# Decay arguments of two batches made on TensorE, later weight loads, key stacks on a second queue, and a new order of the mixers

**Profiler page.** The page is one execution under the profiler, slowest core; times in us unless marked ns, Lnnn a source line. Parts: engine busy times, 40 slices in busy tenths (PEclk is TensorE's granted clock), DMA queues, the critical chain, the costliest instruction groups (busy, mean ns, idle before and its releaser), DMA issues. The chain is left out here.

```text
span 533.6 us, 10144 instructions; the slowest of 8 cores (527.2 to 533.6 us)
## 1 busy us (share of the span) xinstructions
PE 420.4 (79%) x3557; PEld 247.8 (46%) x3557; DVE 339.6 (64%) x902; ACT 253.6 (48%) x495; POOL 211.5 (40%) x257
## 2 busy tenths in 40 slices
PE   4404667676999999999999499899988988978871
PEld 2202334333344434434434388778866744554341
DVE  0302678898978666787872359999896359245522
ACT  0108767666565656766667134343441255402510
POOL 3037777893323022022101139988889040010000
PEclk9856778779799999999999699999997999999887
DMA  6285665564611121322200090111111000100000
GB/s 172 66 254 145 179 184 156 162 187 140 194 34 42 60 60 42 101 71 67 65 2 2 13 278 21 41 39 57 44 41 51 0 12 2 46 1 0 2 2 11
DMA packets 37537, 40.64 MB, mean 76 GB/s; under 512 B 4100, under 2 KB 30838, under 8 KB 37102
## 3 DMA queue, kind: packets, MB, share of 16 engines
q1 hardware_dynamic: 36686, 37.73, 24.8%
q10 hardware_dynamic: 800, 2.26, 1.3%
HBM read 33.21 MB, written 6.69 MB: 75 GB/s over the span
## 5 line engine op out<-in xcount | busy, mean ns | idle before, releaser
L1059 ACT ACTIVATE m_E<-m_Sc 128x1024 f32<-128x1024 f32 x64 | 62.1, 1024 | 22.8 <-PE m_Sc L1356 22.7
L428 PE MATMUL c_L<-held_c_phi,c_xT 128*128 128x128 f32 x512 | 62.3, 275 | 0.7 <-ACT c_xT L304 0.7
L428 PEld LDWEIGHTS c_L<-held_c_phi,c_xT 128*128 128x128 f32 x512 | 61.0, 192 | 3.5 <-ACT c_xT L304 1.1
L325 ACT ACTIVATE c_E<-c_L 128x1024 f32<-128x1024 f32 x32 | 32.8, 1025 | 50.2 <-PE c_L L437 48.2
L1170 DVE CUSTOM_DVE_ANT_0 m_masked_out<-m_ring,m_maskq 128x256 bf16<-128x256 f32 x128 | 45.8, 420 | 13.6 <-PE m_ring L1321 13.6
L1166 DVE TENSOR_REDUCE m_mx<-m_ring 128x2 f32<-128x512 f32 x64 | 40.7, 683 | 13.9 <-PE m_ring L1328 13.1
L362 DVE TENSOR_REDUCE c_M<-c_L 128x128 bf16<-128x1024 f32 x32 | 38.7, 1209 | 15.1 <-PE c_L L428 15.1
L284 POOL TENSOR_TENSOR c_half_sum<-c_E 128x512 f32<-128x512 f32 x32 | 40.6, 1268 | 15.7 <-ACT c_E L325 14.0
L1004 ACT ACTIVATE m_W<-m_W,m_bs 128x128 f32<-128x128 f32 (+1 forms) x128 | 45.9, 444 | 0.0
L922 POOL TENSOR_TENSOR m_W<-m_W,m_future 128x1024 f32<-128x1024 f32 x16 | 37.7, 2365 | 8.4 <-DMA m_W<-gates_g_dram 8.4
L1096 DVE SCALAR_TENSOR_TENSOR m_W<-m_Sc,m_W 128x1024 f32<-128x1024 f32 x16 | 19.6, 1223 | 30.2 <-PE m_Sc L1240 29.0
(11 more groups left out here) (321 smaller groups left out, 855.1 us busy)
## 6 DMA issues: line engine op xcount, KB each, us to landing
m_W<-gates_g_dram SPq DMA_DIRECT2D x8, 1024.0 KB, 6.0
m_b_parts<-m_bparts SPq DMA_DIRECT2D x16, 256.0 KB, 3.7
c_We<-in_c_W SPq DMA_DIRECT2D x16, 256.0 KB, 2.9
m_bq<-m_b_parts SPq DMA_DIRECT2D x32, 96.0 KB
m_bk<-m_b_parts SPq DMA_DIRECT2D x32, 96.0 KB
m_a_parts<-m_aparts SPq DMA_DIRECT2D x32, 64.0 KB, 2.2
m_aq<-m_a_parts SPq DMA_DIRECT2D x32, 48.0 KB
m_ak<-m_a_parts SPq DMA_DIRECT2D x32, 48.0 KB
```

Source lines behind the costliest of these rows:

```text
L325: act.activation(E[:, u % KEPT], L[:, u % RING], ACT.Exp).then_inc(exp_done, 1)
L428: mm = pe.matmul(L[:, u % RING, b, :], xT[:, b, tt * P:(tt + 1) * P], phi[:, c * P:(c + 1) * P], start=b % 4 == 0, stop=True, skip_group_c ...
L1059: act.activation(E[:, (2 * g + kt) % 4, :, :], Sc[:, i, :].rearrange("p (j q) -> p j q", j=GJ), ACT.Exp, scale=SCALE).then_inc(pair_free[i ...
```

**Timings so far.**

| | us |
|---|---|
| median of 3 runs (range) | 536.37 (533.44 to 536.64) |
| profiled execution: its own time, and the span of its slowest core | 535.36, 533.6 |
| first scores of mixer a on TensorE | 45.24 |
| first exponentials of mixer b on ScalarE | 147.2 |
| last work of the mixers, on VectorE | 302.4 |

**Reference program.**

```python
x = layernorm(x + L0_attn(x))             # "a": mLSTM mixer, 8 heads   <- the change acts here
x = layernorm(x + L0_xattn(x, ctx, mask)) # "b": cross attention, 16 heads   <- and here
x = layernorm(x + L0_ffn(x))              # soft mixture of 64 experts
x = layernorm(x + L1_attn(x))
x = layernorm(x + L1_xattn(x, ctx))
x = layernorm(x + L1_ffn(x))

# L0_attn is a recurrence over the tokens, per head:
m_new = max(f_t + m, i_t)
C = exp(f_t + m - m_new) * C + exp(i_t - m_new) * outer(k_t, v_t)
n = exp(f_t + m - m_new) * n + exp(i_t - m_new) * k_t
h_t = (q_t*scale @ C) / (max(abs(q_t*scale @ n), exp(-m_new)) + 1e-6)
```

**Modification.** For batches 0 and 1, TensorE writes the decay argument into PSUM: the row of g is selected and spread over 128 partitions by a matmul with a broadcast column of the identity, and `future`, rounded to bf16 by GpSimd once, is added to the diagonal block by a second matmul. ScalarE reads it there. These batches no longer load W from HBM and GpSimd no longer adds to it. Three of mixer a's remaining weights, the loads of mixer b's weights and masks, and x itself are now issued by pieces of the order instead of ahead of it or early in it. The key stacks of batch 0, of both mixers, are issued by ScalarE's queue, and SyncE keeps the query stacks. VectorE's making of the masks becomes a piece of its own ("g.make") and comes after the gate scan. All values of `STARTS` and `PACE` are new, so the order of all pieces is.

```diff
 
 
 STARTS = {
-    "g.masks0": 0, "g.project0": 113.7, "g.scan0": 198.6, "a.qk0": 644.9, "a.split1": 698.4, "a.split0": 724.8,
...
-    "b.load0": 2613.6, "b.values3": 2668.7, "b.by_token0": 2709.1, "b.turn_out0": 2754.5, "b.residual0": 2815.5,
-    "b.output0": 2918.2, "b.mrow0": 3121.2, "b.apply0": 3171,
+    "g.weights0": 0, "g.project0": 412.7, "a.qk0": 428.8, "g.scan0": 433.5, "g.turn0": 438.9, "a.split1": 471.6,
+    "a.split0": 489.9, "g.make0": 528.4, "a.split2": 529.6, "a.causal0": 559.6, "a.arg0": 609.4, "a.causal1": 639.9,
+    "a.arg1": 667.1, "a.decay0": 681.7, "a.arg2": 694.3, "a.scores0": 724.3, "a.decay1": 724.3, "g.store0": 733.9,
+    "a.load_k0": 737.3, "a.decay2": 740.7, "a.scores1": 759.4, "a.values0": 770.3, "a.scores2": 787,
+    "g.masks0": 788.9, "a.outputs0": 857, "a.by_token0": 896.5, "a.scale0": 941, "a.head_norm0": 961.4,
+    "a.gates0": 979.5, "a.turn0": 1028.3, "a.result0": 1083.6, "a.store0": 1114, "a.load0": 1176.5,
+    "a.apply0": 1196.7, "b.k0": 1234.8, "b.x_turn0": 1263.3, "b.q0": 1300.5, "b.split0": 1329.6, "g.x0": 1332.2,
+    "b.split1": 1356.5, "b.split2": 1399.7, "b.load_k0": 1622.9, "b.value0": 1665.8, "b.max0": 1668.1,
+    "g.context0": 1680.5, "b.max1": 1705.1, "b.max2": 1732, "b.max3": 1794.8, "b.max4": 1831.7, "b.max5": 1841.3,
+    "b.max6": 1904.9, "b.store0": 1927.4, "b.max7": 1932, "b.max_row0": 1976.6, "b.load0": 2096.7, "b.key0": 2150.9,
+    "b.key1": 2159.7, "b.values0": 2170.2, "b.key2": 2247.3, "b.values1": 2287.3, "b.key3": 2330.5,
+    "b.values2": 2362.5, "b.values3": 2395.4, "b.by_token0": 2481, "b.turn_out0": 2493.4, "b.residual0": 2549.1,
+    "b.mrow0": 2554.5, "b.output0": 2582.4, "b.apply0": 2821.3,
 }
-PACE = {"a": (0, 194.9, 366.8, 545.7, 747.3, 1018.4, 1182, 1358.6),
-        "b": (0, 306.4, 665.3, 1007.5, 1357.8, 1706.1, 2055.1, 2406.3), "g": (0,)}
+PACE = {"a": (0, 261.7, 400.3, 581.7, 749.6, 899.7, 1062.5, 1297.5),
+        "b": (0, 324.4, 648.9, 973.4, 1297.8, 1619.5, 1942.4, 2268.5), "g": (0,)}
 MIXER_PLAN = plan_of(" ".join(STARTS))
 
 RING_USES = {"a.outputs": [""], "a.by_token": [""], "a.qk": [""], "a.values": [""], "a.turn": [""], "a.result": [""],
              "b.x_turn": [""], "b.max_row": [""], "b.by_token": ["0", "1"], "b.q": [""], "b.k": [""], "b.value": [""],
              "b.max": [".0", ".1"], "b.turn_out": [""], "b.output": [""], "b.values": [""]}
-PAIR_USES = {"a.scores": [""], "b.key": [".0", ".1"]}
+PAIR_USES = {"a.arg": [""], "a.scores": [""], "b.key": [".0", ".1"]}
+ARGS_BY_TENSOR = 2
+BATCHES_OF = {"a.arg": ARGS_BY_TENSOR, "a.load_k": 1, "b.load_k": 1}
 
 
 def stack_rows(sp, dst, half, parts, windows, landed):
@@ -647,7 +650,7 @@
     def __init__(self, banks, pairs):
         placed = sorted((start + PACE[op[0]][b], at, op, n, b)
                         for at, ((op, n), start) in enumerate(zip(MIXER_PLAN, STARTS.values()))
-                        for b in range(1 if op.startswith("g.") else B))
+                        for b in range(1 if op.startswith("g.") else BATCHES_OF.get(op, B)))
         self.work = [(op, n, b) for _, _, op, n, b in placed]
         self.bank = ring_uses([(f"{op}{n}{u}", b) for op, n, b in self.work for u in RING_USES.get(op, [])], 0, banks)
         self.pair = ring_uses([(f"{op}{n}{u}", b) for op, n, b in self.work for u in PAIR_USES.get(op, [])], 0, pairs)
@@ -680,6 +683,7 @@
         xT = sc.sb("xT", [P, B, S])
         wqk, wvo, wout = sc.sb("wqk", [P, P]), sc.sb("wvo", [P, 2 * D]), sc.sb("wout", [P, D])
         lnw, lnb, future = sc.sb("lnw", [P, D]), sc.sb("lnb", [P, D]), sc.sb("future", [P, P])
+        futureb = sc.sb("futureb", [P, P], BF16)
         az, azu = sc.sb("az", [P, S]), sc.sb("azu", [P, S])
         aparts = sc.sb("aparts", [P, A_SLOTS, S], BF16)
         aq = [sc.sb(f"aq{i}", [P, APAIRS, S], BF16) for i in range(2)]
@@ -734,9 +738,10 @@
             "a_ve", "a_rstd", "a_x_done", "b_parts_done", "b_stored", "mrow", "xres_done", "b_ve", "b_rstd",
             "b_x_done", "spare"))
 
-        consts, wqk_in, weights_in, x_in = (sc.sem(n) for n in ("consts", "wqk_in", "weights_in", "x_in"))
+        consts, wqk_in, weights_in, x_in, future_in, future_done = (
+            sc.sem(n) for n in ("consts", "wqk_in", "weights_in", "x_in", "future_in", "future_done"))
         xT_in = [sc.sem(f"xT_in{n}") for n in range(B // 2)]
-        weights = ((wvo, w["a_wvo"]), (future, w["a_mask"]), (wout, w["a_wout"]),
+        weights = ((wvo, w["a_wvo"]), (wout, w["a_wout"]),
                    (lnw, w["a_lnw"].partition_broadcast(P)), (lnb, w["a_lnb"].partition_broadcast(P)))
         WEIGHTS_IN = 16 * len(weights)
 
@@ -781,6 +786,17 @@
 
         def rows_of(b):
             return slice(NH * b, NH * b + NH)
+
+        def stack_a(eng, b, half, t):
+
+            dst, windows = ((aq, ((1, 0), (2, 1))), (ak, ((1, 1), (0, 1))))[t]
+            stack_rows(eng, dst[b % 2], half, a_dram[b % 2][2 * t + half].rearrange("c (d h) n -> c d (h n)", d=DQ),
+                       windows, a_stack_in[b % 2])
+
+        def stack_b(eng, b, half, t):
+            dst, windows = ((bq, ((0, 0), (1, 1))), (bk, ((5, 1), (4, 1))))[t]
+            stack_rows(eng, dst[b % NB], half, b_dram[b % NB][half].rearrange("c (d h) n -> c d (h n)", d=HD),
+                       windows, b_stack_in[b % NB])
 
         def need(eng, sem, count):
 
@@ -799,8 +815,11 @@
                 sp.dma_start(gates.wg[:], w["a_wg"]).then_inc(gates.w_in, 16)
                 for n in range(1, B // 2):
                     load_xT(n)
-                for dst, src in weights:
-                    sp.dma_start(dst[:], src).then_inc(weights_in, 16)
+                sp.dma_start(future[:, :], w["a_mask"]).then_inc(future_in, 16)
+
+                def weights_of_a(b, n):
+                    for dst, src in weights:
+                        sp.dma_start(dst[:], src).then_inc(weights_in, 16)
 
                 def masks_of_b(b, n):
                     held.load(sp, "b")
@@ -817,6 +836,8 @@
 
                 def maxima_of_gates(b, n):
 
+                    if b < ARGS_BY_TENSOR:
+                        return
                     sp.wait_ge(gates.stored, 16)
                     if b >= NW:
                         wait_bank_free(sp, "a.outputs", b - NW)
@@ -836,9 +857,9 @@
                     need(sp, p_done, 4 * (b - 1))
                     settle(sp, spare)
                     for half in range(2):
-                        for dst, t, slots in ((aq, 0, ((1, 0), (2, 1))), (ak, 1, ((1, 1), (0, 1)))):
-                            stack_rows(sp, dst[b % 2], half, a_dram[b % 2][2 * t + half]
-                                       .rearrange("c (d h) n -> c d (h n)", d=DQ), slots, a_stack_in[b % 2])
+                        stack_a(sp, b, half, 0)
+                        if b > 0:
+                            stack_a(sp, b, half, 1)
 
                 def store_b(b, n):
                     sp.wait_ge(b_parts_done, b + 1)
@@ -854,9 +875,9 @@
                         wait_pair_free(sp, "b.key3", b - NB, ".1")
                     settle(sp, spare)
                     for half in range(2):
-                        parts = b_dram[b % NB][half].rearrange("c (d h) n -> c d (h n)", d=HD)
-                        for dst, slots in ((bq, ((0, 0), (1, 1))), (bk, ((5, 1), (4, 1)))):
-                            stack_rows(sp, dst[b % NB], half, parts, slots, b_stack_in[b % NB])
+                        stack_b(sp, b, half, 0)
+                        if b > 0:
+                            stack_b(sp, b, half, 1)
 
                 def max_rows(b, n):
 
@@ -866,7 +887,7 @@
                         sp.dma_start(bq[b % NB][row:row + 1], nmT[PAIRS * half:PAIRS * half + PAIRS, :])\
                             .then_inc(mrow, 16)
 
-                walk({"g.store": lambda b, n: gates.store(sp), "a.gates": maxima_of_gates,
+                walk({"g.store": lambda b, n: gates.store(sp), "a.gates": maxima_of_gates, "g.weights": weights_of_a,
                       "g.masks": masks_of_b, "g.context": contexts, "g.x": load_x, "a.store": store_a, "a.load": load_a, "b.store": store_b, "b.load": load_b,
                       "b.mrow": max_rows})
 
@@ -913,15 +934,24 @@
 
                     if n == 0:
                         pool.wait_ge(gates.done, 2)
-                        pool.wait_ge(weights_in, WEIGHTS_IN)
                         need(pool, w_done, 3 * (b - 1))
                         settle(pool, spare)
                         pool.tensor_copy(bs[:, b % 2], gates.bT[:, :, rows_of(b)]).then_inc(bs_done, 1)
-                        pool.wait_ge(g_in[b % NW], 16 * (b // NW + 1))
+                    if b < ARGS_BY_TENSOR:
+                        return
+                    if n == 0:
+                        pool.wait_ge(future_in, 16)
+                        pool.wait_ge(g_in[b % NW], 16 * (b // NW + (b % NW >= ARGS_BY_TENSOR)))
                     dst, src = ((slice(S, S + P), slice(P, S)), (slice(0, P), slice(0, P)))[n]
```

(68 more changed lines are left out.)

**Effect.** The edit cost 2.5% of the run time.

The changed kernel takes 550.58 us (median of 4 runs) against 536.5 us before, a ratio of 1.0253 (95% interval 1.0149 to 1.0358). The prediction was 521 us, faster. The profiled execution took 552.0 us, with a span of 550.2 us. One run of each kernel was over 1.5% longer than its fastest, at a lower clock on one die; the ratios, and all times from here on, leave such runs out (here 549.15 against 536.37 us).

A forecast was written before the change was run, and what follows sets the result against it. The prediction took TensorE's waiting to bound the opening, no engine to be full from 50 to 100 us, and TensorE to set the pace from 200 to 250. Gains 12 + 4 - 1 = 15 us gave 521 us, range 511 to 530.

The forecast's parts named there:

- The gate scan off the masks, and the parts back sooner: Opening: gate scan no longer behind masks on VectorE, about 2 us; store and stack load 8 to 10 us, not 18.
- First scores near 33 us, 12 us gained: Opening: TensorE's first scores, at 45.24 us before, start near 33 us, a gain of 12 us.
- The argument products for 1 us: TensorE, batches 0 and 1: 24 products take 11 us, mostly in idle or not full parts; 1 us charged.
- Between 50 and 150 us another 4 us by fewer loads and a new order: Mixers, 50 to 150 us: two W loads and four GpSimd additions gone, new order closes gaps; 4 us gained.
- Everything behind moves as a block: Later mixers, TensorE's own work: everything behind moves forward as a block; no separate size given.
- The strongest way to the other side: ScalarE blocks on key stacks, low clock doubles argument matmuls, order collides: 539 us; slower by over 1% given 0.04.

**Why the prediction was wrong.**

The kernel was forecast at 521 us, 15 us faster, and came out 2.5% slower, 549.15 against 536.37 us. The main cause is work and waiting set ahead of the scores of the first batches, with an order in which nothing behind them catches up. Two pieces of it were measured:

- **The f32 argument products, at half clock on the cores that are slowest: 5.5 to 7.4 us.** With the same products in bf16 and nothing else but a copy changed, the kernel took 543.67 us in place of 549.15; with the old order put back, 543.18 in place of 550.6.
- **The first key stacks on ScalarE's queue: about 9 us, measured with the old order and bf16 products only.** Issued by SyncE again, the kernel took 533.41 us in place of 543.18 (9.8 us by these times, which are from two chips, 8.7 by the ratios to the kernel before, 0.9959 and 1.0121, with intervals apart). The last of mixer a's stack was then issued 2.7 us sooner and was in use 1.7 us later instead of 5.8. One edit moved the stacks of both mixers; how the 9 us divide between them was not measured.

With the old order back, the f32 products cheapened and the stacks on one queue, the 2.5% are gone and 0.4% of gain is left. The first step gives nothing (549.15 to 550.6 us), the second 7.4, the third about 9.

What stays open is the rest of the loss inside the new order. With bf16 products the new order still takes 543.67 us, 1.3% more than before. A wait for the key stack was seen there (10.5 us of standing at the first scores), but not its price at the end; the key stacks were never put back in the new order, and neither was mixer b's load of weights, which leaves at 23 us instead of 7. The order itself, swapped for the old one in the changed kernel, changed no time, but the placing of two pieces came along with it.

The clock is part of the first cause. The changed kernel's eight cores do the same work, and on four of them the clock rose before or during batch 1's products:

| core | granted clock, 56 to 60 us | batch 1's argument products, us | batch 1's last scores, us | span, us |
|---|---|---|---|---|
| 6 | 1.00 | 8.4 | 62.8 | 535.5 |
| 7 | 1.00 | 8.9 | 65.7 | 543.1 |
| 2 | 1.00 | 8.4 | 66.8 | 540.2 |
| 0 | 1.00 | 9.1 | 68.7 | 547.5 |
| 4 | 0.50 | 15.3 | 71.9 | 546.3 |
| 1 | 0.50 | 15.3 | 72.2 | 550.2 |
| 3 | 0.50 | 15.3 | 72.9 | 547.5 |
| 5 | 0.50 | 15.3 | 74.5 | 545.6 |

With the old order in the changed kernel the groups lie apart: the three cores with 9.4 us for these products have spans of 538.2 to 541.6 us, the five with 15 us 544.2 to 549.1. The time of the kernel is that of its slowest core, so the half clock counts. With bf16 products all eight cores need 4.3 to 5.0 us. This is a comparison of cores, not an experiment on the clock.

Point by point:

**The gate scan off the masks, and the parts back sooner.** Right in direction, and too large. Gate scaling started at 16.52 us instead of 19.17, but the scan behind it only 0.7 us earlier and the parts' store 1.1 us earlier (25.98 and 27.11). From that store to the first stack load it took 4.3 us instead of 9.7. From the store to the first scores, forecast at 8 to 10 us, it took 17.3 (before: 18.1).

**First scores near 33 us, 12 us gained.** This step failed: 43.27 us on the slowest core, 2.0 gained, and nothing over the eight cores. The forecast followed the transfers and not the lines of the two engines that got new work. ScalarE's issue of the key stacks stood behind eight exponentials that themselves waited for TensorE (37.87 us, the query stacks at 30.30), and TensorE made arguments until 40.34 us. With the stacks back on SyncE, the products in bf16 and the old order, the first scores started at 37.78 us: even then 7.5 us, not 12.

**The argument products for 1 us.** This is the worst-sized term. The price, 11 us for 24 f32 products, was read at the full clock, 2.4 GHz, and left out the products that add the mask. In the changed kernel the slowest core takes 15.3 us for each of the two batches, 30.7 in all, at the 1.2 GHz level (0.50 granted); at the full clock, on core 6, batch 1's took 8.4. And it was taken that the part between 50 and 100 us had room, since no engine was full. Room in the average is no room in the line: TensorE works in order, batch 1's arguments ran from 50.95 to 66.28 us, batch 1's scores came right behind, and VectorE had them 11.3 us late. Windows of the changed kernel, TensorE only (busy, PEclk, DMA share, GB/s):

```profile
28.00:32.00 4.00, 4.00 (x11) 0.50 0.29 76
...
56.00:60.00 4.00, 4.00 (x11) 0.50 0.88 294
60.00:64.00 4.00, 4.00 (x14) 0.50 0.43 89
64.00:68.00 4.00, 3.97 (x15) 0.50 0.72 246
```

**Between 50 and 150 us another 4 us by fewer loads and a new order.** This failed as well. The new order put on the kernel before gave 552.05 us, 2.9% slower; in the changed kernel its exchange for the old one gave 550.6, no difference: no gap was closed at the end. Doing without the loads of W did help in the new order: with the loads and GpSimd's additions back it took 552.69 us, against 543.67 with bf16 products. In the new order the load for batch 1 stands just ahead of batch 1's parts. In the old order everything that the change removes, with cheap products and one queue, was worth 0.4% in all, about 2 us.

**Everything behind moves as a block.** Right, with the sign turned: between 200 and 300 us TensorE was busy 98.6 of 100 us (before: 92.8), and the delay of 12.7 us at batch 7 of mixer a was 15.9 us at the mixers' end.

**The strongest way to the other side** named ScalarE blocking on the key stacks, the low clock doubling the products and collisions of the new order, for 539 us. The first two are the mechanisms that the runs bear out, the doubling for batch 0 on every core and for batch 1 on four of eight. They were priced at the 12 us of the opening and 3 more, and not at what they do to batch 1.

**What to carry to other kernels.**

Work moved to an engine "that has room" has to be placed in that engine's line: what matters is which product of the critical chain stands right behind it, and at what clock the work will run there. A transfer issued by a compute engine starts when that engine reaches it, not when its data are ready: in the changed kernel the key stacks left 7.6 us after the query stacks. And a second queue does not make the transfer itself faster: in the kernels with bf16 products, with the two queues sending side by side, the stacks took 3.6 to 5.8 us from the end of their issue to the scores, and on one queue, ahead of the rest, 1.7 to 1.9. A list of starts and paces that was made for one set of pieces can cost on another: on the kernel before, the new lists, whole or in part, cost 2.4 to 5.2%.

**What the runs showed of the hardware.**

**On some cores the clock stayed low under work without a pause.** On the slowest core of the changed kernel the granted clock is 0.50, 1.2 GHz, in every window of 4 us from 24 to 72 us. It had fallen there while TensorE mostly waited (0.92 of 4 us busy from 20 to 24). From 43.27 to 66 us TensorE's records follow each other with no idle over 0.3 us, and the clock did not rise. The gate projection, also f32 products of 256 columns, ran at the full clock, 2.4 GHz, from 7 to 16 us. The Trainium skill, "TensorE: Matmul & The Clock Gate", Part 1, says that "the default state is throttled, and activity releases the throttle". On this core the release did not come in 23 us of records without a gap. On four of the eight cores it came, with the same products in the same order: three cores start their first scores within 0.01 us of each other (43.26 to 43.27 us), and the clock is at 2.4 GHz (0.99 and more) from 48 us on core 6 and from 52 us on core 7, and on core 1, the slowest, not before 72. Why is open. With the products in bf16 the mean from 50 to 75 us was 0.77, with 16.3 of 25 us busy, against 0.54 with 24.0 busy in the changed kernel.

**VectorE is slow beside GpSimd.** An operation of the norm on two f32 tiles (128x128) takes 0.35 us as a rule. Beside GpSimd's addition to W it took several times that, in the kernel with the new order alone:

```profile
62.27 2.82 DVE L1131 SCALAR_TENSOR_TENSOR m_ahn<-mh_r,mh_mv,m_lnws 128x128 f32<-128x128 f32 x2 [0.69 <-POOL m_lnbs L934]
62.33 2.35 POOL L921 TENSOR_TENSOR m_W<-m_W,m_future 128x1024 f32<-128x1024 f32 x1
...
65.38 2.33 POOL L921 TENSOR_TENSOR m_W<-m_W,m_future 128x1024 f32<-128x1024 f32 x1
65.51 3.02 DVE L1136 SCALAR_TENSOR_TENSOR m_ahn<-m_ahn,mh_rstd,m_lnbs 128x128 f32<-128x128 f32 x2 [0.42 <-POOL mh_rstd L940]
```

Two pairs of such operations took 2.82 and 3.02 us, somewhat longer than GpSimd's additions beside them (2.35 and 2.33); a pair alone takes 0.60 to 0.62. The Trainium skill, "GPSIMD Engine Reference", section "Specifications", says that GpSimd's SBUF interfaces are shared with VectorE, with contention where a VectorE instruction has two SBUF inputs; these rows agree.
